# Message stage of a graph network: VectorE makes the one-hot and the last bfloat16 part in instructions of two tiles

## What was changed

The low part and the one-hot of a group were each one scalar_tensor_tensor over eight tiles, with a multiplication by 1.0 that changes nothing. Now each is a series of tensor_tensor instructions of two tiles (`SHORT`), four for a full group, with the same operation and types; the last of the series raises the semaphore.

```diff
-SPAN_SPACING, SPAN_SOON, SPAN_CHECK = 3, 16, 12
+SPAN_SPACING, SPAN_SOON, SPAN_CHECK, SHORT = 3, 16, 12, 2
...
                 for g in groups(s, SPAN_MSG_LAG + 1):
                     dve.wait_ge(middle_ready, g + 1)
-                    nc.vector.scalar_tensor_tensor(part(g, 2), below_of(g), 1.0, part(g, 1), ALU.mult, ALU.subtract).then_inc(low_ready, 1)
+                    for j in range(0, tiles_of(g), SHORT):
+                        own = slice(j, min(j + SHORT, tiles_of(g)))
+                        last = nc.vector.tensor_tensor(part(g, 2)[:, own], below_of(g)[:, own], part(g, 1)[:, own], ALU.subtract)
+                    last.then_inc(low_ready, 1)
...
                 for g in groups(s, SPAN_WIN_LAG - 1):
-                    n = tiles_of(g)
                     wait_for(dve, win_summed, g - SPAN_HOTS + 1)
-                    nc.vector.scalar_tensor_tensor(
-                        hot[:, g % SPAN_HOTS, 0:n], t.iota[:].unsqueeze(1).to_broadcast([P, n, P]), 1.0,
-                        rel[:, g * SPAN:g * SPAN + n].unsqueeze(2).to_broadcast([P, n, P]), ALU.mult, ALU.is_equal).then_inc(hot_ready, 1)
+                    for j in range(0, tiles_of(g), SHORT):
+                        n = min(SHORT, tiles_of(g) - j)
+                        last = nc.vector.tensor_tensor(
+                            hot[:, g % SPAN_HOTS, j:j + n], t.iota[:].unsqueeze(1).to_broadcast([P, n, P]),
+                            rel[:, g * SPAN + j:g * SPAN + j + n].unsqueeze(2).to_broadcast([P, n, P]), ALU.is_equal)
+                    last.then_inc(hot_ready, 1)
```

## The program it belongs to

```python
ts = timestamps[:, None]
ef = jax.nn.relu(edge_attr @ We1 + be1) @ We2 + be2
tw = jax.nn.sigmoid(ts @ Wt + bt)
ef = ef * tw
row, col = (edge_index[0], edge_index[1])
combined = jnp.concatenate([x[row], ef], axis=1)
msg = jax.nn.relu(combined @ Wn1 + bn1) @ Wn2 + bn2
out = jax.ops.segment_sum(msg, col, num_segments=x.shape[0])
return out + x
```

## Where the time went without the edit

| | us |
|---|---|
| median of 3 runs | 9577.52 |
| lowest, highest | 9540.46, 9615.29 |
| the profiled execution | 9569.85 |
| its span | 9568.0 |
| TensorE matmul busy | 6880.1 (72%) |
| GpSimd busy | 5926.3 (62%) |
| VectorE busy | 4768.2 (50%) |
| ScalarE busy | 2459.6 (26%) |

### Its profile

The page is one execution under the profiler, slowest core; times in us unless marked ns, Lnnn a source line. Parts: engine busy times, 40 slices in busy tenths (PEclk is TensorE's granted clock), DMA queues, the critical chain, the costliest instruction groups (busy, mean ns, idle before and its releaser), DMA issues.

```text
span 9568.0 us, 106834 instructions
## 1 busy us (share of the span) xinstructions
PE 6880.1 (72%) x34084; PEld 4296.2 (45%) x34084; DVE 4768.2 (50%) x8573; ACT 2459.6 (26%) x2998; POOL 5926.3 (62%) x5857
## 2 busy tenths in 40 slices
PE   4677777777657767777657777777776777777787
PEld 3455444444435555555434444444343444444444
DVE  6878777766534444444244344344343444444444
ACT  2111111111110000000023333333343444444444
POOL 6666665555546655555466666666666666666664
PEclk8778888888868888887678888888888888888888
DMA  3456666666647777777533333333333333333342
GB/s 102 128 167 206 208 222 223 217 211 230 229 145 241 241 239 250 258 244 243 182 96 114 110 112 111 111 108 113 105 113 107 113 114 114 112 108 110 111 118 86
DMA packets 598838, 1523.91 MB, mean 159 GB/s; under 512 B 157137, under 2 KB 290917, under 8 KB 587014
## 3 DMA queue, kind: packets, MB, share of 16 engines
q1 hardware_dynamic: 411075, 1133.17, 35.4%
q0 software_dynamic: 187200, 383.76, 14.7%
HBM read 1374.92 MB, written 141.47 MB: 158 GB/s over the span
## 4 chain that ended last, share of the span: by engine, by line
PE 18%; issue 13%; another core or an unknown queue 11%; DVE 5%; ACT 2%; DVEq 1%; ACTq 0%
PE messages_p_msg L1785 5%; PE messages_p_msg L1788 4%; PE messages_p_edge L1800 3%; PE messages_p_hid L1776 2%; PE messages_win L1761 2%; DVE messages_below L1905 2%; PE messages_win L1743 1%; DVE messages_hot L1909 1%; DVE messages_gated L1900 1%; ACT messages_gate L1824 1%; DVEq L68 1%; DVE messages_parts L1895 1%; ACT messages_hid L1816 0%; ACT messages_product L1833 0%
## 5 line engine op out<-in xcount | busy, mean ns | idle before, releaser
L1704 POOL DMA_INDIRECT messages_rows<-y_d,src_idx x3125 | 3206.2, 1026 | 1599.5 <-issue 917.7
L1110 POOL DMA_INDIRECT sum_x_rows<-in_x,sum_x_edges x1525 | 1557.2, 1021 | 1096.8 <-PE sum_x_win L1200 508.8
L1900 DVE SCALAR_TENSOR_TENSOR messages_gated<-messages_p_edge,be,messages_gate 128x1024 f32<-128x1024 f32 x391 | 502.0, 1284 | 2485.8 <-issue 1282.4
L1110 POOL DMA_INDIRECT sum_z_rows<-z_d,sum_z_edges x1200 | 1161.6, 968 | 877.6 <-PE sum_z_win L1196 342.3
L1785 PE MATMUL messages_p_msg<-messages_rows,identity 128*128 128x512 f32 x1564 | 1014.3, 736 | 600.8 <-issue 597.1
L1788 PEld LDWEIGHTS messages_p_msg<-Wm_e,messages_gated 128*128 128x128 f32 x6250 | 939.7, 215 | 480.3 <-issue 480.3
L1212 PE MATMUL sum_x_build<-sum_x_key_hot,sum_x_low_hot 128*128 128x490 bf16 (+2 forms) x2900 | 868.9, 387 | 324.6 <-DVE sum_x_counts L1408 192.5
L1232 PE MATMUL sum_z_p_loaded<-sum_z_split,sum_z_counts 128*128 128x384 bf16 x2744 | 836.0, 365 | 162.0 <-DMA sum_z_split<-z_parts_d 91.9
L1788 PE MATMUL messages_p_msg<-Wm_e,messages_gated 128*128 128x128 f32 x6250 | 922.8, 296 | 0.0
L1408 DVE SCALAR_TENSOR_TENSOR sum_x_counts<-sum_x_counts,sum_x_build 128x980 f32 (+3 forms) x635 | 648.2, 1021 | 464.1 <-PE sum_x_build L1212 316.7
L1232 PE MATMUL sum_x_p_prod<-sum_x_split,sum_x_counts 128*128 128x385 bf16 x2744 | 710.3, 353 | 190.7 <-DMA sum_x_split<-x_parts_d 137.6
(11 more groups left out here) (274 smaller groups left out, 9529.9 us busy)
## 6 DMA issues: line engine op xcount, KB each, us to landing
sum_x_split<-x_parts_d SPq DMA_DIRECT2D x392, 675.5 KB
sum_z_split<-z_parts_d SPq DMA_DIRECT2D x392, 675.5 KB
messages_when<-in_edge_weight SPq DMA_DIRECT2D x391, 512.0 KB
messages_attr<-in_span_attr SPq DMA_DIRECT2D x391, 256.0 KB
counts_d<-sum_x_counts SPq DMA_DIRECT2D x28, 3136.0 KB
sum_z_counts<-counts_d SPq DMA_DIRECT2D x56, 1568.0 KB
messages_rows<-y_d,src_idx POOLq DMA_INDIRECT x3125
sum_x_rows<-in_x,sum_x_edges POOLq DMA_INDIRECT x1525
```

Of the source, the lines that this page charges most:

```text
L1110: nc.gpsimd.indirect_dma_start(out=rows[:, s % depth, j, :], out_offset=None, in_=table, in_offset=bass.IndirectOffsetOnAxis(ap=edges[:, b ...
L1704: nc.gpsimd.indirect_dma_start(out=rows[:, g % SPAN_DEPTH, j, :], out_offset=None, in_=d["y"], in_offset=bass.IndirectOffsetOnAxis(ap=src_ ...
L1900: nc.vector.scalar_tensor_tensor(gated[:, g % SPAN_GATEDS, :], p_edge[:], t.be2[:, 0:1], gate[:, g % SPAN_GATES], ALU.add, ALU.mult).then_ ...
```

## Measured

Change in run time: +0.70%.

The kernel with the change takes 9634.8 us (median of 10 runs, 9610.22 to 9648.22) against 9562.43 us before (10 runs, 9540.46 to 9615.29): 1.0070 times the time, with an interval of 1.0052 to 1.0089. It is slower by 0.7 per cent, 67 us by that ratio and 72 us between the two medians. The forecast was 9530 us, so the direction was wrong, though the time lies in the range, 5 us inside its upper end.

The account below looks back on a forecast made before the run. No engine was taken as full: the loop through TensorE, ScalarE and VectorE sets most of the message stage's pace, GpSimd part. 9577 - 55 (GpSimd) + 10 (VectorE) gave near 9530 us, range 9390 to 9640.

Parts of the forecast that it names:

- what a faster GpSimd is worth: Message stage: GpSimd sets the pace only in part, so a quarter to a third of its gain counts, about 55 us.
- What GpSimd gains: Message-stage gathers: slipping in between VectorE instructions of 0.4 us takes 0.5 us per group, some 190 us, off GpSimd's time.
- VectorE's share: Low part and one-hot: short instructions add at most 0.9 us per group to VectorE; 10 us enter the sum.
- the slack: VectorE's idle 6.3 us per group before the gated product swallows nearly all added work; perhaps 0 to 30 us show.
- The rival of the forecast: Message stage: GpSimd shut out for whole series, a third of VectorE's 0.9 us delays loop: 9700 us; over 1% slower: 0.12.

## Afterwards

### Why the prediction was wrong

**What was expected.** The forecast was 55 us of gain from GpSimd, less 10 us for VectorE, 9530 us in the sum. The kernel took 9634.8 us, 0.7 per cent more than before (9562.43 us), and 0.45 per cent more in a second comparison on another chip. That the time lies in the forecast's range, 9390 to 9640 us, is owed to the width of the range.

**The main cause.** There was no gain to pass on, and the two short series together cost time through GpSimd's quicker pace. The first half is seen on the page: the 3125 gathers of the message stage became 152.2 us shorter in all, and GpSimd's idle time before them grew by 207.1 us. The second half rests on an experiment. With the changed VectorE code and two small memsets per group on GpSimd, which fill up what the gathers gained (176.4 us of memsets, gathers of 0.974 us as with the change), the kernel took 1.0000 times the time before. VectorE was as busy in it as with the change, 4915.8 against 4916.4 us, so its longer series alone are not the loss. The changed kernel without the memsets took 1.0045 times the time before on a chip of the same speed, with intervals that don't overlap.

**What stays open.** By what path a GpSimd that is ahead sooner makes the stage longer is not known, and the memsets also change when the gathers start, not only how long a group of them takes. The loss needs both series in pieces of two tiles: with the low part alone in pieces the kernel took 0.9972 times the time, with the one-hot alone 1.0013 times, with both in pieces of four tiles 0.9996 times, although the gathers were then at 0.992 us in place of 1.026. Whether it also needs VectorE's longer series is not shown, as no run made the gathers as short with VectorE's time as before. Adding 239.7 us of reductions to VectorE in the kernel before cost 54 us, but made the gathers 88.1 us longer in all as well, so it doesn't say what VectorE's time costs. And the mean granted TensorE clock was lower by 0.003 than that of the kernel before, both in the second comparison of the change and with the reductions, while with the memsets it was not lower (0.8443 against 0.8437). Whether this is a cause or a consequence of the loss, no run tested.

**The step that failed: what a faster GpSimd is worth.** The forecast read GpSimd as the engine nearest to full (10.6 of 12.1 us per group) and passed on a quarter to a third of its gain. The row it rested on points the other way: GpSimd waited 375.4 + 207.3 us in 4500 us, largely for its ring of six groups to come free, and an engine that waits for that is ahead of its reader. With the change these waits were 441.5 + 336.6 us. No share of the gain shows in any time: with 152.2 us off the gathers the kernel was 0.45 to 0.7 per cent slower, and with 105.7 us off them (pieces of four tiles) it took 0.9996 times the time.

**What GpSimd gains: right in kind, a little large.** It was read that a gather started inside a VectorE instruction with two SBUF inputs waits for that instruction's end (1.79 us against 0.94), and that shorter instructions would let it in, for 190 us. Measured: a gather inside a series of pieces took 1.16 us, the mean fell from 1.026 to 0.977 us, and the sum is 152 us. Why the mean stayed at 1.027 us with the low part alone in pieces is open. The Trainium skill, "SBUF — State Buffer", section "Who interferes with whom", has it that a VectorE instruction with two SBUF inputs contends with a GpSimd instruction that reads SBUF, and that the ports they share are an exclusive lock; the trace agrees, as the gather ended 0.81 us behind the instruction of 1.22 us in which it had started. The same section names tensor_tensor among the instructions that contend so, but reports a probe in which it did not stall DMA. Here it slows the gathers like the other kind: with one tensor_tensor of eight tiles for each step the mean gather stayed at 1.028 us. The measurement decides.

**VectorE's share: the length was bounded well, the slack was not refuted.** At most 0.9 us per group was allowed, 0.38 were added, because pieces overlap. It was then taken that an idle time of 6.3 us per group before the gated product swallows it, but for up to 30 us. With the memsets on GpSimd, all of the added time vanished, as forecast. With the reductions, 0.61 us per group, up to 54 us reached the end while VectorE still idled 2071.7 us in 4300 there, if the slower gathers had no part in it. What the forecast left out is the two effects together: it added a gain and a cost as if neither changed the other, and put nothing for their meeting, which is where the 43 to 67 us were.

**The rival of the forecast.** It had GpSimd shut out for the whole series of pieces, at 9700 us. That didn't happen: gathers slip in between pieces. That the kernel did become slower is luck for this rival, as its mechanism was not at work.

**The kind of instruction** is no part of it: tensor_tensor in full length took 0.9996 times the time before.

### What to carry to other kernels

Before a gain on an engine is counted, look at what that engine waits for: if it waits for its own ring to come free, it is ahead, and here shorter instructions on it only made longer waits. Cutting VectorE's two-input instructions into pieces let GpSimd's gathers in, but each piece more costs VectorE time; two pieces of four tiles gave two thirds of the gain on GpSimd that four pieces of two gave, for a third of VectorE's price. Where two halves of a change cost nothing each, time them together too, and on more than one chip. When work is added to one engine to see what its time costs, read the other engines' rows as well: here the additions also slowed the gathers.

### What the runs showed of the hardware

Not expected: TensorE's completions in the message stage reach the other engines late and in bunches. The timeline of the changed kernel near 7035 us:

```profile
7033.26 0.96 PE L1761 MATMUL messages_win<-messages_parts,messages_hot 128*128 128x384 bf16 x3
...
7034.76 0.95 POOL L1704 DMA_INDIRECT messages_rows<-y_d,src_idx  x1 [0.30 <-issue]
...
7035.36 0.48 PE L1761 MATMUL messages_win<-messages_parts,messages_hot 128*128 128x384 bf16 x2 [1.14 <-issue]
...
7036.09 0.32 PE L1761 MATMUL messages_win<-messages_parts,messages_hot 128*128 128x384 bf16 x1 [0.24 <-issue]
...
7037.50 0.33 PE L1761 MATMUL messages_win<-messages_parts,messages_hot 128*128 128x384 bf16 x1 [1.09 <-issue]
...
7038.23 1.11 ACT L1816 ACTIVATE messages_hid<-messages_p_hid,be 128x1024 f32<-128x1024 f32 x1 [9.28 <-remote]
...
7038.54 1.28 DVE L1903 SCALAR_TENSOR_TENSOR messages_gated<-messages_p_edge,be,messages_gate 128x1024 f32<-128x1024 f32 x1 [7.99 <-issue]
7039.19 0.94 POOL L1704 DMA_INDIRECT messages_rows<-y_d,src_idx  x1 [3.49 <-remote]
```

The hidden-layer matmuls that ScalarE waits for here ran from 7025.56 to 7026.69 us, but the trace has the update of their semaphore at 7038.21, within 0.53 us of those of the edge term, the message and the window sums. In the same stretch TensorE issues its window matmuls up to 1.4 us apart, and then ScalarE, VectorE and GpSimd are all let go within a microsecond, ScalarE after 9.28 us and VectorE after 7.99. In the trace, releases of two or more of TensorE's semaphores within 0.35 us were counted: 129 in the message stage before and 153 after, and 126 and 151 of them lie in a stretch in which GpSimd has stopped gathering, at the median 2.3 and 2.5 us behind its last gather. Where two groups lie between such bunches, the distance is 23.6 us in the middle before and 23.5 after, whether the gathers or VectorE's series are longer or shorter. What holds the releases back isn't known, and it isn't shown to be the gathers. The number of bunches doesn't follow the loss: counted in the same way there are 161 with the memsets on GpSimd and 152 in pieces of four tiles, both without a loss, and 99 with the reductions on VectorE, with one. The shortest groups take 8.1 us, the mean is 12.1 to 12.3, so such holds may be a good part of the 4 us between; how large a part was not measured.
